# A graph network on one core: the attention layer's two passes over the edges rewritten as one pass for sorted edges

### What does this kernel compute?

```python
def _L2_gnn_ref(x, edge_index, W, att_src, att_dst, bias):
    loop = jnp.arange(N)
    src = jnp.concatenate([edge_index[0], loop])
    dst = jnp.concatenate([edge_index[1], loop])
    h = (x @ W).reshape(N, H, C)                      # H = 4, C = 32
    a_src = jnp.einsum('nhc,hc->nh', h, att_src)
    a_dst = jnp.einsum('nhc,hc->nh', h, att_dst)
    e = jax.nn.leaky_relu(a_src[src] + a_dst[dst], 0.2)
    m = jax.ops.segment_max(e, dst, num_segments=N)
    ex = jnp.exp(e - m[dst])
    s = jax.ops.segment_sum(ex, dst, num_segments=N)
    alpha = ex / (s[dst] + 1e-16)
    out = jax.ops.segment_sum(h[src] * alpha[:, :, None], dst, num_segments=N)
    return out.reshape(N, H * C) + bias
```

### What does the change do?

A step added to `prepare` computes from the first and last destination of every quad whether the edges are in order throughout, and writes two flags. Each engine's program in `highest_source`, `attention_nodes` and `weighted_sum` is put inside a branch on one flag (their bodies are only indented; one such place is shown), and two new stages stand in a branch on the other. With these inputs the new stages run. `sorted_attention` handles in one iteration the scan of group i+5, the maxima of group i+4, the node terms and logits of group i+2, the product with the rows of group i+1 and the sum of group i; the gathers are issued for group i+8 into a ring of six buffers. A small per-node table (`dst_near`) is stored once, ahead of the loop. `own_weights` computes the self edges' weights at the end. The copy of the destinations turned to edge order (`dst_idx`) is dropped, and ScalarE's table is loaded by hand at the head of these stages. In the diff "..." also stands where a wait is put under a condition for the first groups.

```diff
+            NR = z.groups * QPG
+            v.wait_ge(sem["ends_back"], 32)
+            v.wait_ge(sem["spilled"], 16 * (2 * (3 + HEADS + 3) + 2))
+            firsts, lasts = (r[:, :].rearrange("o (g k) -> o g k", k=QPG) for r in (lo_row, hi_row))
+            step(nc.vector.tensor_tensor(apart[:, 0:NR - 1], lo_row[:, 1:NR], hi_row[:, 0:NR - 1], ALU.subtract))
...
+            step(nc.vector.tensor_scalar(order[:, 0:1], least[:, 2:3], 0.0, -1.0, ALU.is_lt, ALU.mult))
+            step(nc.vector.tensor_scalar(order[:, 1:2], least[:, 2:3], 0.0, -1.0, ALU.is_ge, ALU.mult))
+            step(nc.vector.tensor_copy(m.flags[:, :], order[:, :]))
...
+def chosen(eng, m, name, which):
+    reg = eng.alloc_register(name)
+    eng.load(reg, m.flags[0:1, which:which + 1])
+    return eng.If_lt(reg, 0)
...
+def sorted_attention(nc, z, m):
...
+        R, S2 = 6, QPG * SLOTS
+        AHEAD = 5
+        rows_, hot, idx = sb("rows", [P, R, G, ROW2]), sb("hot", [P, R, G, SLOTS]), sb("idx", [P, R, G], I32)
...
+                def run(f, at):
+                    if g := f(8):
+                        pool.wait_ge(one["idx_staged"], g.no + 1)
...
+                            pool.wait_ge(one["msg_ready"], g.no - (R - 1))
...
+                        for k in range(G):
+                            pool.indirect_dma_start(out=rows_[:, g.slot, k, :], out_offset=None, in_=m.table2[:, :],
+                                                    in_offset=bass.IndirectOffsetOnAxis(ap=idx[:, g.slot, k:k + 1], axis=0)).then_inc(ring["rows_in"][g.slot], 16)
...
+                        sp.dma_start(resets[:, r.par, :], m.resets4[bass.ds(r.no, 1), :].rearrange("o (r e) -> (o r) e", e=P)).then_inc(pair["resets_in"][r.par], 16)
...
+                            sp.dma_start(near[:, n.par, k, :], m.dst_near[bass.ds(start, SLOTS), :]).then_inc(pair["near_in"][n.par], 16)
...
+                    a, d, u, b = f(5), f(4), f(2), f(0)
+                    if d:
+                        pe.wait_ge(one["scanned"], d.no + 1)
...
+                            pe.wait_ge(one["masked"], d.no)
...
+                        nc.tensor.transpose(ps_r, run_t[:, d.par, :], m.ident[0:GH, 0:GH]).then_inc(one["run_turned"], 1)
+                    if u:
+                        pe.wait_ge(one["top_kept"], u.no + 1)
...
+                            pe.wait_ge(one["m_ready"], u.no)
...
+                        for q in range(QPG):
+                            ins_ = nc.tensor.transpose(ps_m[:, q, :], top_c[TOPS:TOPS + HEADS, q * SLOTS:(q + 1) * SLOTS], m.ident[TOPS:TOPS + HEADS, TOPS:TOPS + HEADS])
+                        ins_.then_inc(one["m_turned"], 1)
+                    if b:
+                        pe.wait_ge(one["msg_ready"], b.no + 1)
+                        pe.wait_ge(one["slots_kept"], b.no + 1)
+                        for k in range(QUAD):
+                            for q in range(QPG):
+                                ins_ = nc.tensor.matmul(ps_slot[q * SLOTS:(q + 1) * SLOTS, :], hot[:, b.slot, q * QUAD + k, :], msg[:, b.par, q * QUAD + k, :],
+                                                        start=k == 0, stop=k == QUAD - 1)
+                        ins_.then_inc(one["summed"], 1)
+                    if d:
+                        pe.wait_ge(one["masked"], d.no + 1)
...
+                            pe.wait_ge(one["reduced"], d.no)
+                        for k in range(QUAD):
+                            for q in range(QPG):
+                                t = q * QUAD + k
+                                ins_ = nc.tensor.matmul(ps_q[q * SLOTS:(q + 1) * SLOTS, k, :], hot[:, d.slot, t, :], run_e[:, d.par, t * HEADS:(t + 1) * HEADS],
+                                                        start=True, stop=True)
+                        ins_.then_inc(one["placed"], 1)
+                    if u:
+                        pe.wait_ge(one["m_ready"], u.no + 1)
...
+                            pe.wait_ge(one["logits"], u.no)
+                        for k in range(G):
+                            ins_ = nc.tensor.matmul(ps_terms[:, k, :], hot_t[:, k * P:(k + 1) * P], near[:, u.par, k // QUAD, 0:2 * HEADS], start=True, stop=True)
+                        ins_.then_inc(one["terms_done"], 1)
+                    if d:
+                        pe.wait_ge(one["reduced"], d.no + 1)
...
+                            pe.wait_ge(one["topped"], d.no * QPG)
+                        nc.tensor.matmul(bk_w[TOPS:TOPS + HEADS, 0:S2], tops[:, :], m.ident[:, :], start=True, stop=True).then_inc(one["tops_turned"], 1)
+                    if b:
+                        pe.wait_ge(one["slots_kept"], b.no + 2)
+                        pe.wait_ge(one["added_acc"], b.no * QPG + 1)
+                        pe.wait_ge(one["added_side"], b.no * QPG + 1)
+                        nc.tensor.transpose(ps_turn[:, 0:S2], by_slot[:, b.par, 0:D], m.ident[:, :])
+                        nc.tensor.transpose(ps_turn[0:HEADS, S2:2 * S2], by_slot[:, b.par, D:ROW2], m.ident[:, :]).then_inc(one["turned"], 1)
+                    if a:
+                        pe.wait_ge(one["a_ready"], a.no + 1)
...
+                            pe.wait_ge(one["scanned"], a.no)
+                        nc.tensor.transpose(ps_a, a_e[:, a.par, :], m.ident[:, :]).then_inc(one["a_turned"], 1)
...
+                    i, a, u, b = f(8), f(5), f(2), f(0)
+                    if i:
+                        nc.scalar.copy(idx[:, i.slot, :], cols(m.src_idx, i.no * G, G)).then_inc(one["idx_staged"], 1)
+                    if u:
+                        act.load(at_reg, m.start_row[0:1, bass.ds(u.no * QPG, QPG)])
+                        act.wait_ge(one["topped"], u.no * QPG + 2 * QPG if at is None else min(u.no + 2, NG) * QPG)
...
+                            act.wait_ge(one["m_turned"], u.no)
+                        for q in range(QPG):
+                            base = act.snap(at_reg[q], min_val=0, max_val=z.cols - P)
+                            ins_ = nc.scalar.copy(top_c[TOPS:TOPS + HEADS, q * SLOTS:(q + 1) * SLOTS], m.side[TOPS:TOPS + HEADS, bass.ds(base, SLOTS)])
+                        ins_.then_inc(one["top_kept"], 1)
+                    if b:
+                        act.wait_ge(one["summed"], b.no + 2)
+                        act.wait_ge(one["turned"], b.no + 1)
+                        nc.scalar.copy(by_slot[:, b.par, :], ps_slot).then_inc(one["slots_kept"], 1)
+                    if u:
+                        act.wait_ge(one["logits"], u.no + 1)
...
+                            act.wait_ge(one["summed"], u.no)
+                        nc.scalar.activation(msg[:, u.par, :, D:ROW2], e[:, u.par, :, :], ACT.Exp).then_inc(one["prob_ready"], 1)
+                    if a:
+                        act.wait_ge(ring["rows_in"][a.slot], a.lap * (16 * G) + 16 * G)
...
+                            act.wait_ge(one["a_turned"], a.no - 1)
+                        nc.scalar.activation(a_e[:, a.par, :].rearrange("p (k h) -> p k h", h=HEADS), rows_[:, a.slot, :, D:ROW2], ACT.Identity,
+                                             bias=m.low[:, 0:1]).then_inc(one["a_ready"], 1)
...
+                nc.vector.memset(m.side[0:TOPS + HEADS, :], 0.0).then_inc(one["added_side"], 1)
+                nc.vector.memset(m.acc[:, :], 0.0).then_inc(one["added_acc"], 1)
...
+                    a, d, u, c, b = f(5), f(4), f(2), f(1), f(0)
+                    if d:
+                        v.load(tops_at, m.start_row[0:1, bass.ds(d.no * QPG, QPG)])
+                        v.wait_ge(one["run_turned"], d.no + 1)
...
+                            v.wait_ge(one["placed"], d.no - 1)
+                        per_tile = lambda t: t.rearrange("p (k h) -> p k h", h=HEADS)
+                        nc.vector.scalar_tensor_tensor(per_tile(run_e[:, d.par, :]), bc(cols(m.last, d.no * G, G), HEADS), 0.0, per_tile(ps_r),
+                                                       ALU.is_ge, ALU.mult).then_inc(one["masked"], 1)
+                    if u:
+                        v.wait_ge(pair["near_in"][u.par], u.rnd * 48 + 48)
...
+                            v.wait_ge(one["terms_done"], u.no)
+                        nc.vector.tensor_scalar(hot_t[:, :], loc_t[:, u.par, :], m.row[0:SLOTS, 0:1], None, ALU.is_equal)
+                        v.wait_ge(one["m_turned"], u.no + 1)
+                        nc.vector.tensor_tensor(near_a[:, :, :], ps_m, near[:, u.par, :, SHIFTED], ALU.add).then_inc(one["near_step"], 1)
+                        v.wait_ge(one["near_step"], u.no * 2 + 1)
+                        nc.vector.scalar_tensor_tensor(near_b[:, :, :], near_a[:, :, :], 0.2, near_a[:, :, :], ALU.mult, ALU.max).then_inc(one["near_step"], 1)
+                        v.wait_ge(one["near_step"], u.no * 2 + 2)
+                        nc.vector.tensor_tensor(near[:, u.par, :, TOP], near_b[:, :, :], near[:, u.par, :, OWN], ALU.max).then_inc(one["m_ready"], 1)
+                    if c:
+                        v.wait_ge(one["prob_ready"], c.no + 1)
```

(186 more changed lines are left out.)

562 lines of the change are left out of this document (353 added, 209 removed).

### Where does the old version spend its time?

The page is one execution under the profiler, slowest core; times in us unless marked ns, Lnnn a source line. Parts: engine busy times, 40 slices in busy tenths (PEclk is TensorE's granted clock), DMA queues, the critical chain, the costliest instruction groups (busy, mean ns, idle before and its releaser), DMA issues. The chain is left out here.

```text
span 13823.4 us, 189880 instructions
## 1 busy us (share of the span) xinstructions
PE 8239.2 (60%) x45334; PEld 6397.6 (46%) x45335; DVE 6914.0 (50%) x21070; ACT 3512.1 (25%) x7145; POOL 8321.6 (60%) x8580
## 2 busy tenths in 40 slices
PE   2289999983333333222222455578878777877886
PEld 2266666663333333111111333356666655666665
DVE  8844444452222224222222666765555556777776
ACT  0000000020000002000000000156666655666665
POOL 0066766757777776777776000167777745777774
PEclk6565555565555556555555555577787777788777
DMA  1111111131111114333333433332222222222222
GB/s 40 40 48 48 48 47 48 48 86 52 52 52 52 52 52 130 105 105 105 105 105 88 102 114 114 116 87 70 70 70 71 70 54 66 70 71 70 70 70 70
DMA packets 605461, 1013.15 MB, mean 73 GB/s; under 512 B 208521, under 2 KB 393351, under 8 KB 605237
## 3 DMA queue, kind: packets, MB, share of 16 engines
q0 software_dynamic: 280224, 595.14, 16.8%
q1 hardware_dynamic: 311942, 410.37, 9.8%
q10 hardware_dynamic: 13200, 6.56, 0.2%
HBM read 834.39 MB, written 183.40 MB: 74 GB/s over the span
## 5 line engine op out<-in xcount | busy, mean ns | idle before, releaser
L596 POOL DMA_INDIRECT e_rows<-table,e_idx x4992 | 4829.5, 967 | 2422.1 <-issue 1535.6
L596 POOL DMA_INDIRECT c_rows<-table,c_idx x3328 | 3263.1, 980 | 1288.8 <-issue 1047.2
L564 PE MATMUL e_ps<-e_hot,e_rows 128*128 128x64 f32 x6656 | 1783.2, 414 | 1403.3 <-DMA e_rows<-table,e_idx 1371.3
L564 PEld LDWEIGHTS e_ps<-e_hot,e_rows 128*128 128x128 f32 x6656 | 1480.0, 306 | 1723.2 <-issue 1675.9
L589 DVE TENSOR_TENSOR acc<-acc,e_ps 4x64 f32 (+1 forms) x2496 | 532.4, 213 | 2954.0 <-PEq L660 2376.8
L1891 PEld LDWEIGHTS c_ps<-c_w,c_act_t 128*128 128x128 f32 x6656 | 1269.7, 293 | 836.5 <-issue 465.6
L1891 PE MATMUL c_ps<-c_w,c_act_t 128*128 128x128 f32 x6656 | 1375.9, 391 | 415.7 <-DVE c_act_t L1786 415.2
L626 ACT COPY e_idx<-src_idx 128x8 int32 x416 | 82.0, 197 | 4370.8 <-PEq L660 4299.3
L1884 PE MATMUL c_ps<-c_attr_t,c_w 50*128 50x512 f32 x1664 | 943.3, 692 | 392.1 <-ACT c_attr_t L1942 284.5
L1965 DVE TENSOR_TENSOR c_filt<-c_ps,c_b 128x512 f32<-128x512 f32 x832 | 536.3, 686 | 996.1 <-DMA c_rows<-table,c_idx 978.6
L536 DVE TENSOR_SCALAR c_hot<-lane,loc,w 128x64 f32<-128x64 f32 x3328 | 804.9, 335 | 433.8 <-issue 433.8
(11 more groups left out here) (327 smaller groups left out, 12815.1 us busy)
## 6 DMA issues: line engine op xcount, KB each, us to landing
stash<-e_rows SPq DMA_DIRECT2D x208, 528.0 KB, 2.9
e_rows<-stash SPq DMA_DIRECT2D x208, 528.0 KB, 3.6
c_attr<-in_edge_attr SPq DMA_DIRECT2D x414, 200.0 KB
e_rows<-table,e_idx POOLq DMA_INDIRECT x4992
c_rows<-table,c_idx POOLq DMA_INDIRECT x3328
e_loc_t<-loc_rows SPq DMA_DIRECT2D x208, 128.0 KB, 2.5
n_x<-x SPq DMA_DIRECT2D x75, 256.0 KB, 3.5
x<-n_out POOLq DMA_DIRECT2D x75, 256.0 KB, 3.1
```

The lines of the kernel that those rows point to most:

```text
L564: nc.tensor.matmul(out[:, at:at + SLOTS], left(k), hot[:, g.par, k, 0:SLOTS], start=self.apart or k % QUAD == 0, stop=self.apart or k % QU ...
L596: pool.indirect_dma_start(out=out[:, g.par, k, :], out_offset=None, in_=table[:, :], in_offset=bass.IndirectOffsetOnAxis(ap=idx[:, g.par, ...
```

### What were the times without the change?

| | before |
|---|---|
| time, median of 3 (lowest to highest) | 13843.25 us (13826.24 to 13859.29) |
| the profiled execution, its time | 13825.56 us |
| its span | 13823.4 us |
| busy: TensorE, weight loads, VectorE | 8239.2, 6397.6, 6914.0 us |
| busy: ScalarE, GpSimd | 3512.1, 8321.6 us |
| mean granted TensorE clock | 0.625 |

### What was predicted before the run?

The prediction took the TensorE and VectorE loop, hardly above the gathers, as the bound: 2290 us at 11.0 us per group plus 130 us makes 2420 us replacing 3538 us, so 12,720 us, between 12,530 and 12,980 us.

### Faster or slower?

Faster: a run takes 8.9% less time than it did.

| | before | after |
|---|---|---|
| time, median of 4 runs (lowest to highest) | 13843.56 us (13826.24 to 13859.29) | 12600.38 us (12590.65 to 12610.50) |
| ratio, 95% interval | | 0.9106 (0.9094 to 0.9119) |
| the profiled execution: span | 13823.4 us | 12599.8 us |
| mean granted TensorE clock | 0.625 | 0.637 |

The changed kernel is 1243 us faster by the medians, 1224 us by the spans of the two profiled executions. The third layer's stretch, seen by the same view as the earlier trace rows, is now a setup, one walk, its drain, and the new last stage. The columns are those of the earlier trace rows; the last row is a stretch from the middle of the walk.

A forecast was written before the change was run, and what follows sets the result against it.

The forecast's parts named there:

- one walk in place of two: Third layer: one walk over the 208 groups replaces two, 2420 us for 3538 us, 1120 us less.
- The gathers stay and set a floor of 10.0 us per group: GpSimd in the walk: eight issues of 0.94 us plus 0.30 us between two make 9.97 us per group.
- TensorE and VectorE form a loop of 10.5 to 11.5 us, which sets the pace at 11.0 us: New walk: TensorE's 9.2 us per group plus VectorE's partly exposed tail, hardly above the gathers; 2290 us at 11.0 us.
- the float32 term product: TensorE in the new walk: the node terms, now float32, take an estimated 2.8 us per group.
- the placing of the maxima: TensorE in the new walk: placing the maxima takes about 1.9 us per group.
- VectorE's wide product may stretch the gathers: New walk: the wide product on VectorE may also stretch GpSimd's gathers; no size given.
- The stash and its reading go: Third layer: the stash and its reading back disappear with the second walk; no separate size given.
- Clearing, filling and skipping add 130 us, in all 2420 us for the layer: Around the new walk: clearing, node table store, pipeline filling, turning node maxima and skipped stages add 130 us to 2290 us.
- A loop of over 16.4 us per group, and the kernel would be slower: New walk: every hop between engines is exposed, giving 13,900 us; chance of slower 0.02.

### Why was the prediction right?

The change makes the kernel 1243 us faster, 13843.6 to 12600.4 us, because the second walk over the edges, 1249 us as a stage of its own, is done inside the walk that gathers the rows, and that walk stays bound by GpSimd's gather issues. Shown from both sides: the old kernel with only its second walk left out takes 12,583 us, the same as the changed one; and with 3.0 us per group of TensorE's work taken out of the new walk the time doesn't move (12,585 us). The prediction had the saving right, one walk in place of two at little more than the old first walk's period. It had the limit of the new walk wrong: the gathers set it, not the loop of TensorE and VectorE.

Step by step:

- *The gathers stay and set a floor of 10.0 us per group.* Right. With VectorE's wide operations and TensorE's term product cut to an eighth, the walk takes 9.97 us per group, eight issues of 0.944 us and eight gaps of 0.30 us. For the old first walk's 10.5 us the prediction gave that floor and one issue stretched by 0.41 us, which is 10.4; the other 0.1 is GpSimd's wait for ScalarE's copy of the indices, 11.0 us of 1000.
- *TensorE and VectorE form a loop of 10.5 to 11.5 us, which sets the pace at 11.0 us.* This is the step that was off, in its size and so in what it named as the limit. With half of the gathers left out, so that only the loop binds, it takes 10.03 us per group; the gathers in the full kernel take 10.7 us and are the limit. Within TensorE's sum the float32 term product was too short (3.58 us against 2.8, an estimate for which no row was given) and the placing of the maxima too long (0.97 against 1.9), which nearly cancel; by their rows the parts add up to 9.0 us, near the predicted 9.2. But neighbouring matmuls overlap, and TensorE is busy for only 8.05 us per group (1675.2 / 208 us). That accounts for most of the gap: the loop of 10.03 us is 8.1 us of TensorE and 1.8 us of its wait for VectorE's scan. That the period of 10.7 us lies inside the range given for the loop is luck: the loop lies below that range, and the stretched gathers happen to fall into it.
- *VectorE's wide product may stretch the gathers.* Right, and it is worth more than a remark: mean issue 1034 ns in the new walk, 991 ns in the old first walk, 944 ns undisturbed. With the product cut to an eighth the kernel takes 12,498 us, about 90 us less. The product came over from the second walk, and with it the issues grew by 0.35 us per group against the old first walk (8 x 0.043).
- *The stash and its reading go.* True, and the store is without effect by itself: with the store put back in the new walk the kernel takes 12,581 us. Its reading back was part of the second walk.
- *Clearing, filling and skipping add 130 us, in all 2420 us for the layer.* Too much by about 50 us. The whole stretch of the layer is 2319 us, of which about 15 us (the lowest source and a barrier) stood outside the 3538 us that the prediction replaced; so 2304 us answer to the 2420. Of the 116 us between them some 65 are the period (0.3 us x 208), the rest these overheads.
- *A loop of over 16.4 us per group, and the kernel would be slower.* Far off, at 10.7 us. By the prediction's own sum 16.4 us per group is where the time stays as it was; its 13,900 us would take 16.7.

The predicted 12,720 us missed by 120 us, inside the range.

### What carries over to other kernels?

Where two walks over the same data have different limits, and the walk with gathers leaves TensorE and VectorE mostly idle (in the old one 529 and 620 us busy of 2196 us), fusing them was worth the shorter walk in full, since the fused chain (10.0 us per group) stayed under the gathers (10.7); price the chain per group, counting that neighbouring matmuls overlap, and then check which engine waits: the limit is the one whose idle time is "issue" only. Once the gather issues bound, work on TensorE was free (3.0 us per group moved nothing), and VectorE's wide operations on SBUF were not, though GpSimd never waits for VectorE's results: they hold up the issues that start inside them. The stash's traffic was no saving either, since the DMA engines had room (busy share 0.28 without it, 0.41 with it). And before two kernels' profiles are compared stretch by stretch, see how much a stretch with the same code varies: here one point ahead of the change moved by up to 50 us from one kernel's profile to another.

### What did the runs show of the hardware?

- A gather issue that starts while VectorE runs a wide operation on SBUF ends 0.81 to 0.84 us after that operation, wherever inside it the issue started. In the new walk from 5600 to 7500 us this holds for 310 of the 313 issues that began 0.2 us or more before such an operation's end; the other three began together with it and took 0.94 us. It is seen beside a float32 product of two SBUF tensors, a float32 one-hot of two SBUF tensors, and a one-hot from bf16 with a scalar operand (0.75 us for 1024 elements per partition). Cutting them brings the mean issue from 1034 to 944 ns. The eight short operations on `acc` in the old first walk (0.21 us each, one operand in PSUM) left the issues at 0.94 us. An issue that starts 0.10 to 0.35 us ahead of the bf16 one-hot is held too, more briefly: it ends 0.11 to 0.12 us after the one-hot (0.96 to 1.22 us long).
- TensorE's granted clock stayed at 0.50, the 1.2 GHz level, through the new walk, although TensorE was busy for 763 of 1000 us there and for 242 of 1000 us in the old first walk. The busier engine was granted no more clock.
- One gather issue takes 14.46 us, the only one of its kind; it starts 14 us behind the issue of the store of the node table, 12,800 rows of 64 bytes, and it recurred in each of the five variants of the new walk (13.9 to 14.5 us). The DMA engines move nothing from 5405 to 5415 us, so it isn't waiting for their traffic. It coincides also with the clearing of the 128-partition accumulator (10.83 us), but it begins before that, and the clearing of the same length on 36 partitions at 5389 us leaves the issues beside it at 0.94 and 0.95 us. What holds it is open.

```profile
5386.64 0.38 SPq L1298 DMA_DIRECT2D dst_near<-so_terms  x1
...
5400.44 14.46 POOL L1288 DMA_INDIRECT so_rows<-table,so_idx  x1 [0.30 <-issue]
5402.72 10.83 DVE L1434 MEMSET acc<- 128x12928 f32 x1 [2.64 <-issue]
```
